# Slot-to-token table by one-hot matmuls and gathers per block, in place of 64 scatters

## The chip, the cores and the metric

The kernel runs on one core of a Trainium2 chip. The metric is the device time of one execution in microseconds (us); lower is better. Engines are called PE (TensorE), DVE (VectorE), ACT (ScalarE), POOL (GpSimd) and SP (SyncE, which here only issues DMAs).

## The reference

All data are float32: 8 sequences of 512 rows, 128 features, so 4096 tokens in 32 tiles of 128.

```python
xn = layernorm(x)
q, k, v = xn @ Wq, xn @ Wk, xn @ Wv        # 16 query heads, 8 key heads, width 8
a_dot = softmax(q k^T / sqrt(8)) @ v       # per head, 512 x 512 scores
sigma_q = elu(q)
a_mem = (sigma_q @ memory) / (sigma_q @ memory_norm)
s = a_dot * (1 - w) + a_mem * w            # w = sigmoid(memory_weight)
top2, idx = top_k(xn @ router_w.T, 2)      # 8 experts
gate = softmax(top2)
y = sum_k gate[k] * (gelu(xn @ w1[idx[k]].T + b1) @ w2[idx[k]].T + b2)   # 128 -> 512 -> 128
out = x + s * silu(y)
```

## The kernel before

**Front.** xn is computed and turned, and the router's logits come with the values. DVE picks the two experts of each token and works out, for each of the 8192 pairs of a token and an expert, a slot: a row in a list that is ordered by expert and filled up to halves of 256 rows. `expert_of` says which expert each half belongs to. Twenty blocks (`BLOCKS`) of 512 slots follow from it. SP has meanwhile written zero rows with the token number of a padding row to all slots of `x_slots` in DRAM (20 stores, L392). POOL puts gate and token number beside each row of `xn` and scatters the 4096 rows twice by `slots`, 64 indirect DMAs of 128 rows each (L566). The second half of them comes after the first has landed.

**The memory loop.** While POOL scatters, eight memory steps, one for each sequence, make the queries, the keys and the memory term. PE multiplies by `wqp` (L923) and `wkp` (L927), ACT copies and rounds them to q_split and k_split (L648, L653) and prepares elu (L651 to L656), DVE takes the remainders (`q_lo`, L783; `k_lo`, L786), the memory's quotient (L792, L795) and sigma (L803, L808), PE multiplies sigma by the memory (L940), and SP stores q_split and k_split to DRAM (L403, L407), from where they are loaded in another layout. ACT may overwrite a buffer of q_split only when its store of two steps earlier has landed. DVE's order in a step is `q_lo`, `k_lo`, quotient, sigma. When DVE has finished all steps (`mem_used`), PE begins the main loop.

**The main loop.** All engines run through the same 272 steps k, from -13 (`-LEAD`) to 258 (the code's `slot(k)`; they are called steps here, since a slot is also a row of the expert list). Each engine issues its part of step k in order. In step k, PE computes two score tiles for the maxima of pair k+13 (L976), DVE reduces them (L821, 2 x 128x512), PE computes two score tiles of pair k (L982), ACT takes the exponential (L673), and PE multiplies by the values every second step (L1038, 8 matmuls). Every 8 steps the maxima are turned (L989, L828, L830) and an output is divided (L996, L835, L839). Three PSUM banks stand between PE and DVE, three between PE and ACT.

The expert blocks are laid into these steps: block n begins at k = 21 + 10 n (`MOE_FIRST`, `MOE_STEP`). Its 512 rows are turned in that step (`turn_rows`, L1004), the hidden layer is 16 matmul records in the next (`hidden`, L1015, with DVE's bias additions L845), the gelu 10 steps later (L665), and the four parts of the result every second step from k + 12 (`result`, L1026, 32 records a block; L854). The last result falls in step 226. POOL multiplies by the gate and scatters the rows to `y_tokens` (L573, L578, four indirect DMAs a block). SP loads a block's weights, rows and second weights in `first_part`, `rows_part` and `second_part`. From step 230 on y is loaded again and the output is put together.

Of the kernel before, what the change touches and what calls it, by code (L numbers as in the profile page):

```python
# [31 lines left out]
F32 = mybir.dt.float32  # L32
# [7 lines left out]
P = 128  # L40
# [9 lines left out]
HS = BS // 2  # L50
HALVES = (TOP * BATCH * SEQ + EXPERTS * (HS - 1)) // HS
BLOCKS = (HALVES + 1) // 2
FILLS = BATCH * SEQ // HS
GATE, TOKEN = DM, DM + 1
# [17 lines left out]
MOE_FIRST, MOE_STEP = 21, 10  # L72
# [9 lines left out]
C_ALL = C_PAD + 4  # L82
# [39 lines left out]
def block_at(k, offset):  # L122

    n = (k - MOE_FIRST - offset) // MOE_STEP
    return n if (k - MOE_FIRST - offset) % MOE_STEP == 0 and 0 <= n < BLOCKS else None
# [6 lines left out]
def gelu_at(k):  # L132
    return block_at(k, MOE_STEP + 1)


def result_at(k):

    last = k - (MOE_FIRST + MOE_STEP * BLOCKS + 2)
    if 0 <= last < 4:
        return BLOCKS - 1, last  # L140
    for q in range(4):
        n = block_at(k, MOE_STEP + 2 + 2 * q)
        if n is not None and n < BLOCKS - 1:
            return n, q
    return None


def first_part_at(k):

    for n in range(BLOCKS):  # L150
        t = MOE_FIRST + MOE_STEP * n - 5
        if k == t - (t - 6) % 8:
            return n
    return None


def rows_part_at(k):

    for n in range(BLOCKS):
        t = MOE_FIRST + MOE_STEP * n - 3  # L160
        if k == t - (t - 6) % 8:
            return n
    return None


def second_part_at(k):

    for n in range(BLOCKS):
        t = MOE_FIRST + MOE_STEP * n - 1
        if k == t + (6 - t) % 8:  # L170
            return n
    return None
# [44 lines left out]
def build(nc, x, wq, wk, wv_router, mem_block, mem_weight, w_experts, b1_experts, b2_experts, consts_in, out):  # L217
    ctx = ExitStack()
    with ctx:
# [3 lines left out]
        def sem(name):  # L223
# [3 lines left out]
        x_slots = nc.dram_tensor("x_slots", [BLOCKS * BS, XW], F32, kind="Internal").ap()  # L227
# [18 lines left out]
        pad_no = consts[:, C_PAD:C_PAD + 4]  # L246
        xs = sb("xs", [P, TILES, DM])
# [15 lines left out]
        pads = sb("pads", [P, 4, XW])  # L263
# [25 lines left out]
        y_ids = sb("y_ids", [P, 2, 4], U32)  # L289
# [19 lines left out]
        gates = sb("gates", [P, 2, TILES])  # L309
# [3 lines left out]
        slots = sb("slots", [P, 2, TILES], U32)  # L313
# [11 lines left out]
        zeros_stored = sem("zeros_stored")  # L325
# [8 lines left out]
        gates_ready, gate_placed, slots_ready, experts_ready = (  # L334
            sem(k) for k in ("gates_ready", "gate_placed", "slots_ready", "experts_ready"))
        scattered = [sem("scattered0"), sem("scattered1")]
# [19 lines left out]
        y_ids_ready, y_gated, y_stored = (sem(k) for k in ("y_ids_ready", "y_gated", "y_stored"))  # L356
        pads_set = sem("pads_set")
# [9 lines left out]
        x_slot_blocks = x_slots.rearrange("(n h p q) d -> n p h (q d)", h=2, p=P, q=2)  # L367
# [14 lines left out]
        def _(sp):  # L382
# [7 lines left out]
            sp.wait_ge(pads_set, 2)  # L390
            for n in range(BLOCKS):
                sp.dma_start(x_slot_blocks[n], pads[:].rearrange("p (h q) d -> p h (q d)", h=2)).then_inc(zeros_stored, 16)  # L392
# [3 lines left out]
            sp.dma_start(q_rows[:, HL:HL + 2], q_stack[:, 0:2].bitcast(F32)).then_inc(zeros_stored, 16)  # L396
# [46 lines left out]
            def rows_part(n):  # L443

                if n == 0:
                    for k in range(2):
                        sp.wait_ge(scattered[k], 16 * TILES)
                if n >= 4:
                    sp.wait_ge(y_gated, n - 3)
                sp.dma_start(x_rows[:, n % 4].rearrange("p (h q) d -> p h (q d)", h=2), x_slot_blocks[n])\  # L450
                  .then_inc(rows_in[n % 4], 16)

            def second_part(n):

# [669 lines left out]
```

## Time and profile before

| | |
|---|---|
| median of 3 runs | 645.6 us (645.24 to 645.63) |
| profiled execution: its own time | 643.68 us |
| profiled execution: span of the trace | 641.9 us |
| mean granted PE clock | 0.922 of full |
| busy: PE, DVE, ACT, POOL | 81%, 79%, 67%, 34% |
| first L976 of the main loop | 88.1 us |

The span is what the trace covers. The table's shares are averages over stages that differ: in the front much waits for DMA, and in the main loop PE is busy nearly always.

### The profile page before, as it was taken

What the parts mean: (1) busy time and instruction counts of PE and PEld (TensorE: products, weight loads), DVE (VectorE), ACT (ScalarE), POOL (GpSimd) and SP (SyncE); (2) the same over time, 40 slices, a digit from 0 to 9 for tenths busy, and PEclk for the clock granted to TensorE, in tenths of its full rate; (3) what the DMA queues carried; (4) which work ended last, traced back from release to release, by engine and by line L of the source; (5) the groups of instructions that cost most, each with busy time, mean ns of one, the idle gap of its engine ahead of it and who ended that gap; (6) DMA issues with size and microseconds to landing.
All of it is one profiled execution on the core that took longest, in us unless ns stands there. A gap on an engine that the chain in (4) does not pass through costs nothing.

```text
span 641.9 us, 11134 instructions
## 1 busy us (share of the span) xinstructions
PE 519.5 (81%) x3444; PEld 267.1 (42%) x3444; DVE 506.3 (79%) x1084; ACT 431.5 (67%) x723; POOL 219.1 (34%) x270
## 2 busy tenths in 40 slices
PE   0837645777999999999999999999999999685675
PEld 0713221223555455545545455545545455241121
DVE  5687768898888988888888988888888888678661
ACT  2634411675887778877887788777877788757552
POOL 3407757740033123321233123321233123324450
PEclk9977965999999999999999999999999999989555
DMA  9906653234314443234431344322543314108240
GB/s 266 267 2 187 213 166 101 71 103 110 101 49 134 106 134 106 61 114 127 122 110 55 97 139 130 101 68 68 157 119 94 83 49 140 38 23 214 59 115 16
DMA packets 69800, 70.85 MB, mean 110 GB/s; under 512 B 15984, under 2 KB 49008, under 8 KB 69744
## 3 DMA queue, kind: packets, MB, share of 16 engines
q1 hardware_dynamic: 65136, 60.65, 33.5%
q0 software_dynamic: 4608, 9.51, 4.5%
q8 instruction: 28, 0.46, 0.3%
q14 instruction: 28, 0.23, 0.1%
HBM read 45.85 MB, written 23.74 MB: 108 GB/s over the span
## 4 chain that ended last, share of the span: by engine, by line
PE 54%; DVE 14%; ACT 14%; issue 6%; DMA 4%; SPq 4%; POOL 3%; DVEq 0%; ACTq 0%; POOLq 0%
PE ps L1038 16%; PE ps L976 15%; PE ps L1026 11%; DVE neg_max L821 8%; PE ps L1015 3%; ACT h_f L665 3%; PE ps L996 3%; ACT L666 3%; ACT L665 3%; DMA k_rows<-k_split 2%; ACT probs L673 2%; SPq L489 2%; PE ps L982 1%; PE ps L913 1%; DMA y_tokens<-y_rows,y_ids 1%
## 5 line engine op out<-in xcount | busy, mean ns | idle before, releaser
L673 ACT ACTIVATE probs<-ps 128x512 f32<-128x512 f32 x512 | 278.1, 596 | 150.3 <-PE ps L982 150.2
L821 DVE TENSOR_REDUCE neg_max<-ps 128x1 f32<-128x512 f32 x512 | 329.5, 685 | 51.9 <-PE ps L976 39.6
L976 PE MATMUL ps<-k_rot,q_stack 32*128 32x512 f32 x512 | 134.2, 517 | 63.0 <-DVE neg_max L821 41.9
L1038 PE MATMUL ps<-probs,v_pair 128*32 128x512 f32 x1024 | 145.1, 640 | 1.2 <-ACT probs L673 1.2
L982 PE MATMUL ps<-q_stack,k_rot 32*128 32x512 f32 x512 | 133.7, 518 | 4.7 <-ACT probs L673 4.7
L976 PEld LDWEIGHTS ps<-k_rot,q_stack 32*128 32x128 f32 x512 | 51.3, 190 | 182.4 <-DVE neg_max L821 123.1
L1026 PE MATMUL ps<-scratch,h_f 128*128 128x128 f32 x640 | 93.6, 290 | 0.5
L578 POOL DMA_INDIRECT y_tokens<-y_rows,y_ids x80 | 78.3, 978 | 33.4 <-issue 18.3
L1026 PEld LDWEIGHTS ps<-scratch,h_f 128*128 128x128 f32 x640 | 78.3, 193 | 23.3 <-issue 15.9
L1015 PE MATMUL ps<-x_cols,scratch 128*128 128x256 f32 x320 | 78.7, 389 | 0.0
L845 DVE TENSOR_TENSOR h_f<-ps,bias 128x512 f32<-128x512 f32 x80 | 55.1, 688 | 29.4 <-PE ps L1015 29.4
L596 POOL TENSOR_TENSOR att<-att,o_tmp 128x128 f32<-128x128 f32 x31 | 14.5, 467 | 170.2 <-DVE o_tmp L839 169.9
L566 POOL DMA_INDIRECT x_slots<-xn,slots x64 | 63.1, 985 | 19.6 <-issue 18.9
L1015 PEld LDWEIGHTS ps<-x_cols,scratch 128*128 128x128 f32 x320 | 57.6, 190 | 25.4 <-DVE h_f L845 12.6
L982 PEld LDWEIGHTS ps<-q_stack,k_rot 32*128 32x128 f32 x512 | 49.3, 189 | 18.4 <-ACT probs L673 13.8
L572 POOL CAST y_ids<-x_rows 128x4 uint32<-128x4 f32 x20 | 3.8, 188 | 128.0 <-DVE y_rows L854 128.0
L665 ACT ACTIVATE h_f<-h_f 128x2048 f32<-128x2048 f32 x20 | 38.2, 1911 | 0.2
L1038 PEld LDWEIGHTS ps<-probs,v_pair 128*32 128x32 f32 x1024 | 20.7, 110 | 31.3 <-issue 15.0
L665 ACT ACT_TABLE_LOAD x20 | 25.7, 1283 | 0.4
L666 ACT ACT_TABLE_LOAD x20 | 25.7, 1283 | 0.4
L854 DVE TENSOR_TENSOR y_rows<-ps,b_rows 128x128 f32<-128x128 f32 x80 | 22.6, 282 | 4.2 <-PE ps L1026 3.7
L996 PE MATMUL ps<-consts,pv_sb 128*128 128x128 f32 x128 | 21.8, 296 | 3.9 <-DVE y_rows L854 0.9
(101 smaller groups left out, 390.2 us busy)
## 6 DMA issues: line engine op xcount, KB each, us to landing
scratch<-in_w_experts SPq DMA_DIRECT2D x80, 256.0 KB, 2.7
x_slots<-pads SPq DMA_DIRECT2D x20, 260.0 KB, 5.3
x_rows<-x_slots SPq DMA_DIRECT2D x20, 260.0 KB, 3.0
q_stack<-q_rows SPq DMA_DIRECT2D x128, 36.0 KB
q_rows<-q_split SPq DMA_DIRECT2D x16, 256.0 KB
b_rows<-in_b_experts SPq DMA_DIRECT2D x40, 64.0 KB, 3.5
xs<-in_x SPq DMA_DIRECT2D x8, 256.0 KB, 4.8
k_rows<-k_split SPq DMA_DIRECT2D x16, 128.0 KB
```

What stands on the lines that cost most here:

```text
L566: pool.indirect_dma_start(out=x_slots, out_offset=bass.IndirectOffsetOnAxis(ap=slots[:, k, t:t + 1], axis=0), in_=xn[:, t, :], in_offset=N ...
L578: pool.indirect_dma_start(out=y_tokens, out_offset=bass.IndirectOffsetOnAxis(ap=y_ids[:, n % 2, q:q + 1], axis=0), in_=y_rows[:, q, :], in ...
L665: A.activation(h, h, ACT.Gelu).then_inc(gelu_ready, 1)
L666: A.activation(warm[:, 0:1], eps[:], ACT.Exp)
L673: A.activation(probs[:, t % 8, :], ps[:, scalar_bank("exp", t), :], ACT.Exp, scale=SCALE)\
L821: V.tensor_reduce(neg_max[:, u % 2, 4 * j + c:4 * j + c + 1], ps[:, vector_bank("maxima", t), :], AX.X, ALU.max, negate=True).then_inc(vec ...
L845: V.tensor_tensor(h_f32[:, n % 2, f, :].rearrange("p (h s) -> p h s", h=2), ps[:, vector_bank("hidden", n, f), :].rearrange("p (h s) -> p ...
L976: T.matmul(ps[:, vector_bank("maxima", 2 * i + j - j0), :], q_stack[r, u % 4, P * c:P * (c + 1)], k_rot[r, u // 2 % 3, :], start=True, sto ...
L982: T.matmul(ps[:, scalar_bank("exp", 2 * k + j - j0), :], k_rot[r, u // 2 % 3, P * c:P * (c + 1)], q_stack[r, u % 4, :], start=True, stop=T ...
L1015: ins = T.matmul(ps[:, vector_bank("hidden", n, f), r], w1[:, n % 2, h, P * f:P * (f + 1)], x_cols[:, r], start=True, stop=True)
L1026: ins = T.matmul(ps[:, 3, 0:DM], h_f32[:, n % 2, f, P * q:P * (q + 1)], w2[:, n % 2, q // 2, P * f:P * (f + 1)], start=(f == 0), stop=(f = ...
L1038: ins = T.matmul(ps[32 * j:32 * j + 32, 7, :], v_pair[:, u // 2 % 2, c, VW * j:VW * j + 32], probs[:, 4 * (c % 2) + j, :], start=(c == 0), ...
```

## The change

Nothing is scattered before the main loop any more. SP stores `xn`, with the gate and a gate step beside each row, in token order to `xn_rows` (one DMA of 2.1 MB). In each of the eight memory steps DVE builds two one-hot tiles for 8 of the 64 slot columns, of the slot's high part (8 x 80 elements) and of its low part (8 x 128 elements); POOL multiplies the first by the token number (8 x 80 elements, in place); PE adds 8 matmuls of 128x128 by 128x80 into one PSUM bank. After the loop that bank holds for each of the 10240 slots its token number (plus 1), or zero. Six small DVE operations turn it into `ids`, and PE's main loop waits for them (`ids_ready`). For each block POOL then gathers 512 rows of `xn_rows` with four indirect DMAs, 6 steps ahead of the block. The zero stores, the 64 scatters, and SP's loads of rows are gone. POOL works out the gate of a row from `second` and the gate step with two small operations a block.

Block n begins at `START[n]`, which is -7, 3, 15, 27, 37, 49, ... 197, 209 (steps of 10 or 12); the last gelu (k = 222) and the last result (k = 226) stay where they were.

```diff
-MOE_FIRST, MOE_STEP = 21, 10
+START = [-7 + 10 * n + 2 * (7 * n // 10) for n in range(BLOCKS + 1)]
...
-            for n in range(BLOCKS):
-                sp.dma_start(x_slot_blocks[n], pads[:].rearrange("p (h q) d -> p h (q d)", h=2)).then_inc(zeros_stored, 16)
...
+            sp.wait_ge(gates_ready, 2)
+            sp.dma_start(xn_rows.rearrange("(t p) d -> p t d", p=P), xn[:]).then_inc(xn_stored, 16)
...
                 if n == 0:
                     sp.wait_ge(experts_ready, 1)
+                    sp.wait_ge(sigma_ready, BATCH)
...
-            def rows_part(n):
...
             for k in range(2):
                 sp.wait_ge(rows_stored[k], 16 * ROW_STORES * BATCH // 2)
+            first_part(0)
...
-            pool.memset(pads[:], 0.0).then_inc(pads_set, 1)
-            pool.wait_ge(pads_set, 1)
-            pool.wait_ge(in_w, 16 * W_LOADS)
-            pool.tensor_copy(pads[:, :, TOKEN], pad_no).then_inc(pads_set, 1)
...
-                for t in range(TILES):
-                    pool.indirect_dma_start(out=x_slots, out_offset=bass.IndirectOffsetOnAxis(ap=slots[:, k, t:t + 1], axis=0),
-                                            in_=xn[:, t, :], in_offset=None).then_inc(scattered[k], 16)
+            for c in range(BATCH):
+
+                pool.wait_ge(high_ready, c + 1)
+                k, t = c * TABLE // TILES, slice(c * TABLE % TILES, c * TABLE % TILES + TABLE)
+                pool.tensor_tensor(high_hot[:, c % 2], high_hot[:, c % 2],
+                                   token_no[:, k, t].unsqueeze(2).to_broadcast([P, TABLE, TILES_OUT]), ALU.mult).then_inc(hot_ready, 1)
+
+            pool.wait_ge(ids_ready, 1)
+            pool.wait_ge(xn_stored, 16)
+
+            def gather_rows(n):
+
+                if n >= 4:
+                    pool.wait_ge(y_gated, n - 3)
+                for q in range(4):
+                    pool.indirect_dma_start(out=x_rows[:, n % 4, q, :], out_offset=None, in_=xn_rows,
+                                            in_offset=bass.IndirectOffsetOnAxis(ap=ids[:, 0, 4 * n + q:4 * n + q + 1], axis=0))\
+                        .then_inc(rows_in[n % 4], 16)
...
-            V.tensor_copy(slots[:], slot_f[:]).then_inc(slots_ready, 1)
+            link(V.tensor_copy(slot_i[:], slot_f[:]))
+            link(V.tensor_scalar(slot_i[:], slot_i[:], P - 1, None, ALU.bitwise_and))
+            link(V.tensor_copy(slot_low[:], slot_i[:]))
+            V.tensor_tensor(slot_high[:], slot_f[:], slot_low[:], ALU.subtract).then_inc(slots_ready, 1)
...
+                    if st >= 2:
+                        dve.wait_ge(table_psum, b - 1)
+                    low, high = [P, TABLE, P], [P, TABLE, TILES_OUT]
+                    V.tensor_tensor(high_hot[:, st % 2], high_no.unsqueeze(1).to_broadcast(high),
+                                    high_all[:, bass.ts(b, TABLE)].unsqueeze(2).to_broadcast(high), ALU.is_equal)\
+                     .then_inc(high_ready, 1)
+                    V.tensor_tensor(low_hot[:, st % 2], low_no.unsqueeze(1).to_broadcast(low),
+                                    low_all[:, bass.ts(b, TABLE)].unsqueeze(2).to_broadcast(low), ALU.is_equal)\
+                     .then_inc(low_ready, 1)
                     dve.wait_ge(q_act_ready, b * 3 + 1)
...
+                    c = b - 1
+                    pe.wait_ge(low_ready, b)
+                    pe.wait_ge(hot_ready, b)
+                    for t in range(TABLE):
+                        ins = T.matmul(ps[:, 4, 0:TILES_OUT], low_hot[:, c % 2, t, :], high_hot[:, c % 2, t, :],
+                                       start=(c == 0 and t == 0), stop=(c == BATCH - 1 and t == TABLE - 1))
+                    ins.then_inc(table_psum, 1)
...
             pe.wait_ge(mem_used, BATCH)
+            pe.wait_ge(ids_ready, 1)
             for k in range(-LEAD, LAST):
                 slot(k)
```

## Rows read from the trace of the kernel before

**Rows 1.** Busy time by stretch (stretch, then PE, PEld, DVE, ACT, POOL; clock, DMA).

```profile
70.00:80.00 10.00, 6.18 (x24) 2.76 (x24) 7.05 (x15) 5.18 (x10) 7.55 (x9) 1.00 0.68 213
91.00:110.00 19.00, 9.83 (x27) 3.55 (x27) 15.78 (x27) 0.35 (x1) 11.29 (x14) 0.50 0.41 120
130.00:142.00 12.00, 8.62 (x73) 2.78 (x69) 11.22 (x21) 9.08 (x17) 5.87 (x8) 1.00 0.40 116
200.00:300.00 100.00, 93.50 (x671) 51.13 (x670) 84.70 (x161) 79.78 (x128) 29.01 (x39) 1.00 0.41 114
```

**Rows 2.** Timeline of DVE in the memory loop (start, us, instruction, idle before).

```profile
71.53 0.69 DVE L783 TENSOR_TENSOR q_split<-ps,q_split 128x512 fp32r<-128x512 f32 x1 [1.45 <-ACT scratch L651]
...
76.51 0.69 DVE L783 TENSOR_TENSOR q_split<-ps,q_split 128x512 fp32r<-128x512 f32 x1 [1.22 <-ACT scratch L651]
...
79.45 0.69 DVE L808 SCALAR_TENSOR_TENSOR scratch<-ps,scratch 128x512 f32<-128x512 f32 x1
```

**Rows 3.** The waits, longest first (total us, times, longest).

```profile
ACT q_split L648 <- DMA k_rows<-k_split: 14.3, 6, 3.0
```

**Rows 4.** Timeline of DVE around the slot numbers.

```profile
39.38 0.42 DVE L742 TENSOR_TENSOR probs<-consts,top_f 128x256 f32<-128x256 f32 x1
39.72 0.42 DVE L743 TENSOR_TENSOR probs<-consts,top_f 128x256 f32<-128x256 f32 x1
...
47.64 0.19 DVE L773 CAST slots<-slot_f 128x64 uint32<-128x64 f32 x1
47.76 0.69 DVE L783 TENSOR_TENSOR q_split<-ps,q_split 128x512 fp32r<-128x512 f32 x1
```

**Rows 5.** Timeline of PE in the front and at the main loop's start.

```profile
31.45 1.97 PE L913 MATMUL ps<-wvr,xnT 128*128 128x80 f32 x16
...
55.62 1.16 PE L940 MATMUL ps<-memb,scratch 128*128 128x130 f32 x8 [0.19 <-DVE scratch L808]
...
84.81 2.10 PE L940 MATMUL ps<-memb,scratch 128*128 128x130 f32 x8 [3.46 <-DVE scratch L808]
88.12 0.79 PE L976 MATMUL ps<-k_rot,q_stack 32*128 32x512 f32 x2 [1.21 <-DVE att L795]
```

**Rows 6.** Timeline of ACT: the standard deviations of the layernorm.

```profile
16.68 0.32 ACT L620 ACTIVATE std<-mv,eps 128x32 f32<-128x32 f32 x1
```

**Rows 7.** Timeline of PE: the turned maxima of two units, 8 steps apart.

```profile
128.59 0.28 PE L989 MATMUL ps<-consts,neg_max 128*16 128x128 f32 x1
...
140.50 0.28 PE L989 MATMUL ps<-consts,neg_max 128*16 128x128 f32 x1
```

**Rows 8.** Timeline of DVE: maxima of steps 51 and 53; block 3 begins at 51.

```profile
202.68 1.29 DVE L821 TENSOR_REDUCE neg_max<-ps 128x1 f32<-128x512 f32 x2 [0.43 <-PE ps L976]
...
210.18 1.29 DVE L821 TENSOR_REDUCE neg_max<-ps 128x1 f32<-128x512 f32 x2
```

**Rows 9.** The chain that ended last: gelus of blocks 2 and 6, a scatter's landing.

```profile
204.33 1.28 ACT L665
...
286.93 1.28 ACT L665
...
578.24 2.98 DMA y_tokens<-y_rows,y_ids
```

**Rows 10.** Timeline of DVE: one step before the exponentials begin.

```profile
106.44 1.29 DVE L821 TENSOR_REDUCE neg_max<-ps 128x1 f32<-128x512 f32 x2 [0.28 <-PE ps L976]
```

**Rows 11.** Timeline of POOL: one of the 64 scatters.

```profile
50.44 0.96 POOL L566 DMA_INDIRECT x_slots<-xn,slots  x1 [0.30 <-issue]
```

**Rows 12.** Timeline of DVE and POOL at the end, operations that overlap.

```profile
602.62 1.19 POOL L608 TENSOR_TENSOR xnT<-xnT,xn 128x512 f32<-128x512 f32 x1
602.67 1.69 DVE L866 SCALAR_TENSOR_TENSOR xnT<-xn,xnT 128x512 f32<-128x512 f32 x1
...
606.57 0.68 DVE L866 SCALAR_TENSOR_TENSOR xnT<-xn,xnT 128x512 f32<-128x512 f32 x1
606.73 0.83 POOL L596 TENSOR_TENSOR att<-att,o_tmp 128x128 f32<-128x128 f32 x1 [0.42 <-DVE o_tmp L839]
```

More of the change, by code:

```diff
@@ L122, in block_at @@
 def block_at(k, offset):
-    n = (k - MOE_FIRST - offset) // MOE_STEP
-    return n if (k - MOE_FIRST - offset) % MOE_STEP == 0 and 0 <= n < BLOCKS else None
+    return START.index(k - offset) if k - offset in START[:BLOCKS] else None
 def hidden_at(k):
@@ L132, in gelu_at @@
 def gelu_at(k):
-    return block_at(k, MOE_STEP + 1)
+    return START.index(k - 1) - 1 if k - 1 in START[1:] else None
 def result_at(k):
-    last = k - (MOE_FIRST + MOE_STEP * BLOCKS + 2)
-    if 0 <= last < 4:
-        return BLOCKS - 1, last
+    if 0 <= k - START[BLOCKS] - 2 < 4:
+        return BLOCKS - 1, k - START[BLOCKS] - 2
     for q in range(4):
-        n = block_at(k, MOE_STEP + 2 + 2 * q)
-        if n is not None and n < BLOCKS - 1:
-            return n, q
+        n = block_at(k, 2 + 2 * q)
+        if n is not None and n >= 1:
+            return n - 1, q
     return None
 def first_part_at(k):
-    for n in range(BLOCKS):
[L151 to L160, printed above, removed]
+    for n in range(1, BLOCKS):
+        t = START[n] - 5
         if k == t - (t - 6) % 8:
@@ L441, in first_part, with second_part @@
                       .then_inc(w1_in[n % 2], 16)
-            def rows_part(n):
+            def second_part(n):
                 if n == 0:
[L446 to L453, printed above, removed]
+                    sp.wait_ge(mem_psum, BATCH)
                 if n >= 2:
@@ L489, in slot @@
                             sp.dma_start(tiles[:, b * TPB:(b + 1) * TPB, :], y_token_tiles[i, b]).then_inc(y_in[b], 16)
[L490 removed]
+                for part, n in ((first_part, first_part_at(k)), (second_part, second_part_at(k))):
                     if n is not None:
@@ L608, in slot @@
                     pool.tensor_tensor(y_first[:, r, :], y_first[:, r, :], y_second[:, r, :], ALU.add).then_inc(f_sum, 1)
-            for k in range(LAST):
+            for k in range(-LEAD, LAST):
                 slot(k)
@@ L691, in slot @@
                     A.activation(y_second[:, r, :], y_first[:, r, :], ACT.Tanh).then_inc(f_tanh, 1)
-            for k in range(LAST):
+            for k in range(-LEAD, LAST):
                 slot(k)
@@ L749, in _ @@
             dve.wait_ge(tgap_ready, 1)
-            link(V.tensor_scalar(gates[:, 0, :], tgap[:], 0.25, 0.25, ALU.mult, ALU.add), wait=False)
-            V.tensor_scalar(gates[:, 1, :], tgap[:], -0.25, 0.25, ALU.mult, ALU.add).then_inc(gates_ready, 1)
+            V.tensor_scalar(xn[:, :, GATE], tgap[:], 0.25, 0.25, ALU.mult, ALU.add).then_inc(gates_ready, 1)
+            V.tensor_scalar(xn[:, :, GATE_STEP], tgap[:], -0.5, None, ALU.mult).then_inc(gates_ready, 1)
             dve.wait_ge(sums_psum, 1)
```

99 lines of the change are left out of this document (62 added, 37 removed).

## The prediction

> **What bounds the kernel now.** I read the busy time by stretch first [rows 1]. From 200 to 300 us PE is busy 93.5% and DVE 84.7%: with expert blocks in the steps PE sets the pace. From 130 to 142 us, the same steps without an expert block, DVE has 94% and PE 72%: there DVE sets the pace. From 91 to 110 us only maxima are made; PE's granted clock is 0.50 of full, that is 1.2 GHz, and PE and DVE take turns. In the memory loop (70 to 80 us) nobody is full: DVE 71%, PE 62%. Then the timeline of DVE, for the rhythm of the memory loop [rows 2]: `q_lo` starts 4.98 us after the one before, but sigma, the last operation of a step, ends 3.6 us after its `q_lo` began (79.45 + 0.69 - 76.51). The rest is idle time before `q_lo`, and the waits say what for: ACT's q_split needs the store of two steps before (14.3 us in six waits) [rows 3]. So DVE has 1.2 to 1.4 us to spare in each of the 8 memory steps, and no more. The scatters of POOL, whose rows block 0 needs at step 21, run beside all this, and nothing on the path waits for them but that block.
>
> **The front: one-hot tiles on DVE.** Each memory step gets two new DVE operations ahead of `q_lo`, of 640 and 1024 elements a partition. The price per element: 128x256 took 0.42 us and 128x512 took 0.69 [rows 4], so 1.05 ns an element; started back to back, the 256 take 0.34 [rows 4]. That gives 0.34 + 384 x 1.05 ns = 0.74 us and 0.34 + 768 x 1.05 ns = 1.15 us, together 1.9. A memory step then holds 3.6 + 1.9 = 5.5 us of DVE work. The idle 1.4 us is used up, and DVE becomes the bound: ACT's wait for the store allows 4.98, which is less than 5.5. Before, the 8 steps took from 47.76 [rows 4] to the last sigma, on which PE's last L940 starts at 84.81 [rows 5]: 37.0 us. Afterwards 8 x 5.5 = 44.0, +7.0. I add 1.5 for the first steps, where PE begins at its lower clock after an idle stretch and has more to do in each step than before. **+8.5 us.**
>
> PE's 8 new matmuls a step are 16 records like L913's: 1.97 us at the full clock, and 1.97 x 2.10 / 1.16 = 3.6 at half, by the two L940 [rows 5]. PE had 6.2 us of work in 10 us [rows 1], 3.1 a step; with 2.0 it has 5.1 of 5.5, at the full clock still under DVE, and they stand behind L940 where only q(b+1) waits for them. At half clock PE would need some 9.5 a step (5.1 x 1.85) and would be the bound. I take the full clock, which a PE at 62% kept from 70 to 80 us [rows 1]. Both ends stay for the range.
>
> POOL's multiplication of the 640 elements needs the first tile, finishes while DVE does `q_lo` and `k_lo`, and PE wants it only in the next step: nothing. Whether it collides with DVE is the first rival.
>
> **The front: smaller pieces.** The slot numbers end with four small linked operations in place of one cast; one such (0.19 us [rows 4]) costs about 0.23 with its link: +0.8. The memsets of POOL begin 6 us sooner, as `pads` and its wait are gone, so that ACT's standard deviation (16.68 [rows 6]), which its chain of table loads and the `ones` held up, starts on DVE's variances; these end some 0.4 us sooner by the end of their rows (16.2): -0.4. SP now waits for the gates ahead of its stores, but its next store would wait for `k_lo` in any case; the 2.1 MB store of xn begins with the gates, an estimated 6 us before the slot numbers at 47.64, takes 10 us at the 213 GB/s of the memory loop [rows 1], and is over by 52, when the first store of q_split is issued (47.64 + 0.8 + 1.9 + 1.3 for `q_lo` and `k_lo` = 51.6). Nothing. The zero stores and 64 scatters had their DMA time beside work: their end brings nothing.
>
> **The front: its tail.** Before, PE's last L940 took 2.10 (half clock), then two DVE operations, and L976 began at 88.12: 3.3 us after sigma [rows 5]. Now: L940 at full clock 1.16, the table's matmuls 1.97, six DVE operations of 80 columns at 0.23 = 1.4, and 0.3 for three hand-overs: 4.8. **+1.5** (+4 if PE runs at half clock).
>
> The main loop so begins 8.5 + 0.8 - 0.4 + 1.5 = 10.4 us later, at 98.5 us.
>
> **The main loop.** Is the work in steps k cheaper where it now lies? Eight steps without a block take 140.50 - 128.59 = 11.9 us, 1.49 each [rows 7]. Steps 51 and 52, in which block 3 is turned and its hidden layer made, take 210.18 - 202.68 = 7.50 [rows 8] against 3.0 of two plain ones: the hidden part costs 4.5 on top. A whole block period of 10 steps is (286.93 - 204.33) / 4 = 20.65 us [rows 9], so the four result parts and the rest cost only 20.65 - 14.9 - 4.5 = 1.25. Spreading the blocks adds plain steps between them, which cost 1.49 (or a little less: between two result steps an empty one is 1.43, by the starts of the maxima there), and takes the same number of plain steps of 1.49 away ahead of the blocks. That is no gain: 28 x 0.05 = 1.4 at most, left out. The one thing that moves out of a stage is block 0's turning and hidden layer, to steps -7 and -6. It saves 4.5 where it was. In its new place PE takes turns with DVE at half clock, a step is 1.29 + 0.28 = 1.57 [rows 10], and if all of the 4.5 is PE's and runs at half clock it is 4.5 x 2.10 / 1.16 = 8.2 [rows 5]: cost 4.5 to 8.2. PE's clock may in return stay full in some of these 16 steps; 1.57 against 1.49, and 2.6 more where the exponentials begin, read off the timeline as 26.5 us for steps -13 to 2 against 23.8: at most 2.7 back. Net -2.7 to +3.7; I take **+1**.
>
> The gathers: 4 x (0.96 + 0.30) = 5.0 us of POOL for a block [rows 11] and 3.0 to land [rows 9], beside the same for the scatter to `y_tokens`: 13 of 20 us, hidden. Only block 0's is close: issued when the main loop begins, landed 8.3 us later, and wanted at step -7, after 6 steps of 1.57 and the scores, 10.2 us. Hidden by 2 us; at full clock, by none. Removed from SP: a load a block, nothing waited for it. The end of the kernel, from step 221 on, is as before.
>
> **Sum.** 10.4 + 1 = +11.4 us. The profiled span goes from 641.9 to 653.3, the execution from 643.68 to 655.1; the runs' median is 1.9 above the profiled execution, so 645.6 + 11.4 = **657 us**. A difference of less than 0.2% (1.3 us) is called none.
>
> **The rivals.**
> First, DVE's low tile and POOL's product exclude each other. Of operations with two inputs in SBUF, one waits: L866 at 602.67 took 1.69 instead of 0.68 while POOL's L608 ran, and POOL's L596 took 0.83 behind L866 [rows 12]. If POOL gets in ahead of the low tile, each step is longer by its 640 elements, 1.19 x 640 / 512 = 1.5 us, 8 x 1.5 = +12: 669 us. Against it: the low tile is issued behind the high one at once, while POOL needs the high one's semaphore; who comes first keeps the other out, and then it is POOL that waits, which costs nothing.
> The Trainium skill (SBUF — State Buffer, "Who interferes with whom") has this as a rule: a DVE instruction with two SBUF inputs and a GpSimd instruction that reads SBUF exclude each other for a whole instruction, and the issue order decides. The trace agrees; by the rule too the low tile goes first.
>
> Second, PE at half clock in the memory loop: 8 x (7 to 9.5 - 5.5), 12 us or more and 2.5 in the tail: 670 us.
>
> Third, on the other side: the wider spacing pays. If PE is the bound among blocks, an added plain step costs there only PE's 8.62/8 = 1.08 us [rows 1] in place of 1.49: 28 x 0.41 = -11.5, and with the full clock in the first 16 steps -2.7 more: 643 us. It decides where an added step costs less than 1.49 - 11.4/28 = 1.08. Against it stand the empty steps between result steps, which cost 1.43 already.
>
> Fourth, between: the front is shorter than its DVE sum (no stall at its start, full clock in the first steps): 650 us.
>
> **Chances.** Forecast 0.58 (652 to 662), collision 0.10, half clock 0.07, between 0.12, spacing pays 0.13, of which 0.08 ends faster by over 0.2%, 0.03 within it and 0.02 slower. The range leaves out the spacing case and the ends of the others. Range 649 to 670; the likeliest case's own is 652 to 662. Faster 0.08, same 0.03, slower 0.89.
>
> **What would show it.** Starts of `q_lo` in memory steps 5.5 us apart with no idle time on DVE; the low tile at 1.2 us (2.7 if POOL goes first); first L976 near 98.5 us; from there to step 221 as long as before, within 3 us; steps 51 and 52 still 7.5; the added steps 1.4 to 1.5 each. I am wrong if `q_lo` is late for another reason (a store of q_split behind that of xn), if PE's clock is half in the memory loop, or if an added step costs near 1.1.

## The result, and the profile after

The changed kernel takes 652.5 us (median of 10 executions, 646.99 to 656.88), the kernel before 645.6 (10 beside them on the same chip): a ratio of 1.0095, 95% interval 1.0064 to 1.0126. (The ratio leaves out one execution of each, the longest, 656.88 and 654.96, in which the chip was in a slower state.) It is slower, by 6 to 7 us where 11.4 were forecast; 652.5 lies in the range and at the lower edge of the likeliest case. The profiled execution took 651.02 us, its span 649.0 against 641.9, so 7.1 us longer. Where they are:

| | before | after | measured | forecast |
|---|---|---|---|---|
| first tile (before: first `q_lo`) | 47.76 | 48.85 | +1.1 | +0.4 |
| from there to PE's last memory matmuls | 37.05 | 45.01 | +8.0 | +8.5 |
| from there to the first scores for maxima | 3.31 | 4.28 | +1.0 | +1.5 |
| first maxima to maxima of step 218 | 459.53 | 459.50 | 0.0 | +1 |
| from there to the end of the span | 93.4 | 90.8 | -2.6 | 0 |

(The third row begins 10.0 us later on PE and 9.7 later on DVE, since PE's first two matmuls took 0.49 instead of 0.79.)

DVE's timeline after, at the end of the slot numbers and at the starts of three memory steps, answers to [rows 4]:

```profile
47.90 0.19 DVE L778 CAST slot_i<-slot_f 128x64 int32<-128x64 f32 x1
...
48.85 0.82 DVE L794 TENSOR_TENSOR h_f<-consts,slot_high 128x640 f32<-128x640 f32 x1
...
53.24 0.81 DVE L794 TENSOR_TENSOR h_f<-consts,slot_high 128x640 f32<-128x640 f32 x1
...
59.54 0.82 DVE L794 TENSOR_TENSOR h_f<-consts,slot_high 128x640 f32<-128x640 f32 x1 [0.81 <-PE ps L983]
```

And in the middle of the memory loop, in place of [rows 2]:

```profile
71.81 0.81 DVE L794 TENSOR_TENSOR h_f<-consts,slot_high 128x640 f32<-128x640 f32 x1
72.55 1.22 DVE L797 TENSOR_TENSOR x_rows<-consts,slot_low 128x1024 f32<-128x1024 f32 x1
73.68 0.68 DVE L804 TENSOR_TENSOR q_split<-ps,q_split 128x512 fp32r<-128x512 f32 x1
...
76.76 0.69 DVE L829 SCALAR_TENSOR_TENSOR scratch<-ps,scratch 128x512 f32<-128x512 f32 x1
77.36 0.81 DVE L794 TENSOR_TENSOR h_f<-consts,slot_high 128x640 f32<-128x640 f32 x1
```

The steps are 5.55 us apart and DVE goes from one operation to the next: the 1.45 and 1.22 us of idle time that stood ahead of `q_lo` are gone. The busy time by stretch (columns as in [rows 1]) says the same: DVE 9.75 of 10 us in the memory loop. With expert blocks in the steps PE has a little less to do in 100 us than before, POOL, which now gathers and scatters, a half more (45.20 against 29.01):

```profile
70.00:80.00 10.00, 9.26 (x55) 6.00 (x55) 9.75 (x17) 5.22 (x10) 3.92 (x2) 1.00 0.53 159
...
200.00:300.00 100.00, 91.76 (x662) 49.25 (x654) 84.68 (x159) 79.48 (x129) 45.20 (x58) 1.00 0.36 100
```

POOL's timeline has the product in the same memory step. It begins when the high tile ends (71.81 + 0.81) but takes 2.17 us: it ends 1.1 us after the low tile's own end at 73.77, so it seems to stand still until then. The low tile takes its 1.22:

```profile
72.71 2.17 POOL L550 TENSOR_TENSOR h_f<-h_f,consts 128x640 f32<-128x640 f32 x1 [3.37 <-DVE h_f L794]
```

PE's timeline, for the table's matmuls early and late and for the tail (with [rows 5]):

```profile
55.84 3.54 PE L983 MATMUL ps<-h_f,x_rows 128*128 128x80 f32 x16
...
93.86 1.16 PE L976 MATMUL ps<-memb,scratch 128*128 128x130 f32 x8 [2.50 <-DVE scratch L829]
94.85 1.91 PE L983 MATMUL ps<-h_f,x_rows 128*128 128x80 f32 x16
98.14 0.49 PE L1019 MATMUL ps<-k_rot,q_stack 32*128 32x512 f32 x2 [1.38 <-issue]
```

PE in step -6, where block 0's hidden layer now is. It begins at the half clock; the granted clock goes to full at 113.0, 3.2 us into it. Below it the same work of a later block, cut in two, all at the full clock:

```profile
109.81 5.26 PE L1058 MATMUL ps<-x_cols,scratch 128*128 128x256 f32 x16
...
178.11 1.03 PE L1058 MATMUL ps<-x_cols,scratch 128*128 128x256 f32 x4
...
180.07 2.86 PE L1058 MATMUL ps<-x_cols,scratch 128*128 128x256 f32 x12
```

Last, a place that neither part of the change touches. SP issues 16 loads of y (L482), and behind them the two stores of the maxima's rows (L462), for which PE then waits. The first two of SP's 16 loads, the last, both stores, and PE's next matmul:

```profile
588.65 0.42 SPq L482 DMA_DIRECT2D xnT<-y_tokens  x1
589.12 0.50 SPq L482 DMA_DIRECT2D xn<-y_tokens  x1
...
600.88 0.84 SPq L482 DMA_DIRECT2D xn<-y_tokens  x1
601.76 0.86 SPq L462 DMA_DIRECT2D q_stack<-m_hi  x1
602.67 0.53 SPq L462 DMA_DIRECT2D q_stack<-m_lo  x1
```
```profile
606.66 0.79 PE L1019 MATMUL ps<-k_rot,q_stack 32*128 32x512 f32 x2 [7.89 <-DMA q_stack<-m_lo]
```

The kernel before has the same stall (its PE timeline):

```profile
598.03 0.80 PE L976 MATMUL ps<-k_rot,q_stack 32*128 32x512 f32 x2 [7.88 <-DMA q_stack<-m_lo]
```

### The profile page after: what moved, and what is told of

It is laid out like the page before. It is cut to its first block, busy times and chain, and to the rows that moved or that the text cites. A ratio compares the mean times of both kernels' runs of the same rounds, so it can differ in the third digit from the quotient of the medians.

```text
span 649.0 us, 11452 instructions
## 1 busy us (share of the span) xinstructions
PE 531.3 (82%) x3572; PEld 282.9 (44%) x3572; DVE 522.2 (80%) x1109; ACT 431.9 (67%) x723; POOL 254.1 (39%) x308
## 4 chain that ended last, share of the span: by engine, by line
PE 57%; ACT 15%; DVE 14%; issue 7%; SPq 3%; DMA 2%; POOL 2%; DVEq 0%; ACTq 0%; POOLq 0%
PE ps L1081 15%; PE ps L1019 15%; PE ps L1069 12%; DVE neg_max L857 6%; ACT h_f L670 3%; ACT L671 3%; ACT L670 3%; PE ps L1058 3%; PE ps L1039 3%; ACT probs L678 3%; SPq L482 2%; PE ps L1047 1%; PE ps L949 1%; PE ps L983 1%; ACT x_cols L691 1%
## 5 line engine op out<-in xcount | busy, mean ns | idle before, releaser
L1019 PE MATMUL ps<-k_rot,q_stack 32*128 32x512 f32 x512 | 132.8, 511 | 62.2 <-DVE neg_max L857 35.3
L1081 PE MATMUL ps<-probs,v_pair 128*32 128x512 f32 x1024 | 142.8, 631 | 1.2 <-ACT probs L678 1.2
L580 POOL DMA_INDIRECT y_tokens<-y_rows,ids x80 | 79.0, 987 | 23.9 <-issue 18.3
L561 POOL DMA_INDIRECT x_rows<-xn_rows,ids x80 | 76.8, 960 | 28.6 <-issue 21.6
L1058 PE MATMUL ps<-x_cols,scratch 128*128 128x256 f32 x320 | 80.1, 395 | 0.0
L576 POOL TENSOR_TENSOR y_rows<-y_rows,y_gate 128x512 f32<-128x512 f32 x20 | 20.8, 1040 | 65.5 <-DVE y_rows L890 65.3
L1081 PEld LDWEIGHTS ps<-probs,v_pair 128*32 128x32 f32 x1024 | 20.6, 110 | 30.9 <-issue 15.7
L550 POOL TENSOR_TENSOR h_f<-h_f,consts 128x640 f32<-128x640 f32 x8 | 17.3, 2164 | 39.1 <-DVE h_f L794 39.1
L691 ACT COPY x_cols<-ps 128x512 f32<-128x512 f32 x20 | 11.9, 596 | 19.6 <-PE ps L1047 19.6
## 6 DMA issues: line engine op xcount, KB each, us to landing
xn_rows<-xn SPq DMA_DIRECT2D x1, 2080.0 KB, 13.1
```

What stands on the lines that cost most here:

```text
L561: pool.indirect_dma_start(out=x_rows[:, n % 4, q, :], out_offset=None, in_=xn_rows, in_offset=bass.IndirectOffsetOnAxis(ap=ids[:, 0, 4 * n ...
L580: pool.indirect_dma_start(out=y_tokens, out_offset=bass.IndirectOffsetOnAxis(ap=ids[:, 1, 4 * n + q:4 * n + q + 1], axis=0), in_=y_rows[:, ...
L1019: T.matmul(ps[:, vector_bank("maxima", 2 * i + j - j0), :], q_stack[r, u % 4, P * c:P * (c + 1)], k_rot[r, u // 2 % 3, :], start=True, sto ...
L1058: ins = T.matmul(ps[:, vector_bank("hidden", n, f), r], w1[:, n % 2, h, P * f:P * (f + 1)], x_cols[:, r], start=True, stop=True)
L1081: ins = T.matmul(ps[32 * j:32 * j + 32, 7, :], v_pair[:, u // 2 % 2, c, VW * j:VW * j + 32], probs[:, 4 * (c % 2) + j, :], start=(c == 0), ...
```

## The experiments

Each was compared with the kernel before on its own chip; "first maxima" is the start of DVE's first maxima, a "step" the time between the starts of two steps' maxima. Lines after an edit shift by a few. Apart from the two kernels "before", "low tile twice" and the three with 16-bit tiles, the rows have the changed kernel's front unaltered. With its first profile these are eight profiles of one front, and their first maxima lie between 94.0 and 99.4 us, so a few us in that column are not yet a difference between kernels.

| kernel | median us | ratio to before | first maxima | step -13 to 217 |
|---|---|---|---|---|
| before | 645 | 1 | 88.95 | 458.0 |
| changed, again | 651.2 | 1.0105 (1.005 to 1.016) | 98.0 | 459.8 |
| blocks at old places | 657.0 | 1.0204 (1.0145 to 1.0264) | 94.4 | 470.0 |
| the same, again | 655.5 | 1.0145 (1.0103 to 1.0188) | 94.0 | 459.2 |
| block 0 alone early | 654.7 | 1.0134 (1.0093 to 1.0176) | 99.4 | 460.7 |
| blocks 0 and 1 early | 651.7 | 1.0088 (1.0055 to 1.0121) | 95.2 | 459.1 |
| low tile twice | 668.5 | 1.0367 (1.0311 to 1.0423) | 117.0 | |
| 16-bit tiles | 648.4 | 1.0067 (1.0035 to 1.0099) | 95.1 | 457.8 |
| changed, loads of y split | 644.5 | 0.9967 (0.9932 to 1.0003) | 98.5 | 459.9 |
| before, loads of y split | 638.9 | 0.9903 (0.9872 to 0.9935) | 89.5 | 459.2 |
| tight blocks | 641.2 | 0.9932 (0.9898 to 0.9965) | 98.5 | |
| 16-bit tiles, loads split | 639.9 | 0.9929 (0.9904 to 0.9954) | 95.0 | 458.2 |
| 16-bit tiles, tight blocks | 638.0 | 0.9887 (0.9856 to 0.9918) | 96.6 | |

**The changed kernel again.**

> The changed kernel once more, as the anchor of this group. Its first ten times spread over 10 us (647.0 to 656.9) where those of the kernel before spread over 4, so its place on this chip is wanted. Theory (the front pays, the main loop is neutral): first maxima of the main loop at 98.6 us give or take the clock of TensorE in the first memory steps, ratio 1.006 to 1.013.

It took 651.2 us, ratio 1.0105, with the first maxima at 98.0, all as expected. But the 98.0 is made up otherwise than the 98.6 of the first profile: the memory steps are 1.9 us shorter, and from PE's last memory matmuls to the first scores it took 6.8 us instead of 4.3, as the granted clock had fallen to half at 89.8 us.

### Does the place of the blocks matter?

**All blocks at their old places**, the rest of the change kept:

```diff
-START = [-7 + 10 * n + 2 * (7 * n // 10) for n in range(BLOCKS + 1)]
+START = [21 + 10 * n for n in range(BLOCKS + 1)]
```

> The changed kernel with its blocks back at steps 21 + 10 n; table, gathers and front stay. Theory: where the blocks lie is worth nothing, so the time stays within 0.3% of the changed kernel (649 us span, from the first maxima to step 217 458 us as in both kernels); block 0's hidden part then costs 4.3 to 4.5 at step 22 instead of 4.3 at step -6. Rival (the spacing pays, up to 11.5 us, and hides the front's cost): 5 to 11 us slower than the changed kernel, 655 to 660 us span.

It took 657.0 us, 6 more than the changed kernel. Its main loop is 12 us longer up to step 217, and all of it lies in steps 3 to 18: steps 7 and 8 took 1.61 and 2.63, against 1.31 and 1.46 in the kernel before. The busy time by stretch shows why, in three rows from 126 us: PE busy 8.1 to 8.3 of 10 us at a granted clock of 0.50, 1.2 GHz:

```profile
126.00:136.00 10.00, 8.14 (x39) 2.57 (x40) 6.37 (x11) 5.94 (x12) 0.00 (x0) 0.50 0.08 22
136.00:146.00 10.00, 8.32 (x40) 2.01 (x42) 6.25 (x14) 4.52 (x10) 4.45 (x5) 0.50 0.11 28
146.00:156.00 10.00, 8.32 (x44) 2.34 (x36) 6.18 (x11) 5.35 (x10) 0.40 (x1) 0.50 0.16 43
```

The kernel before has the very same attention steps there and had the full clock from step 3 on. Three runs were made to tell whether the blocks decide this. `START` was `[-7] + [21 + 10 * n for n in range(1, BLOCKS + 1)]`, then `[-7, 3] + [21 + 10 * n for n in range(2, BLOCKS + 1)]`, and then all blocks at the old places once more.

> The changed kernel with block 0 alone at its new place (-7); blocks 1 to 19 lie where they lay before (31, 41, ..., 211). The run with all blocks at the old places had PE at the half clock up to step 19 and took 657.0 us, the changed kernel 651.2. The theory that PE's work in steps -13 to 20 decides when its full clock comes: block 0's hidden layer at -6 is made at the half clock and is too little by itself; its results at 5, 7, 9 and 11 are more work in steps that PE already binds, so the full clock comes between steps 5 and 12, and the median falls to 653 to 655 us. The rival: the placement doesn't matter to the clock, it comes at chance; then the median is at 651 to 652 or at 657 for reasons that the trace shows elsewhere (the full clock at step 3 or at step 19).

> The same with blocks 0 and 1 at their new places (-7 and 3), blocks 2 to 19 at their old ones (41, ..., 211). The theory: block 1's hidden layer at step 4 is the work that brings the full clock in the changed kernel (there the steps are at full clock from step 5 on), so this one goes as the changed kernel does, 651 to 652 us, although 18 of 20 blocks lie where they lay before. The rival, that the wider spacing of the later blocks is worth something at full clock: then it stays at 655 us or more.

> The changed kernel with all blocks at their old places once more. Its first profile had PE at the half clock up to step 19, the kernel before, with the same steps, up to step 2 or 4. The theory that the full clock comes at chance while there is no expert block, and that a block's work ends the wait: another execution can have it anywhere between steps 3 and 20; each two steps at the half clock cost 4.24 us in place of 2.8, so executions should lie between 647 (at once) and 660 us (step 19), median 652 to 657. The rival, that the changed front leaves something behind that holds the clock down in this placement: again the half clock up to step 19, and all executions near 657 us.

With block 0 alone early the full clock came at step 7; with two, in step 4, inside block 1's hidden layer (the step took 7.11 us). This kernel has 18 of 20 blocks at their old places and is as fast as the changed one. The wider spacing of the later blocks is therefore worth nothing: 459.1 us up to step 217, where the changed kernel's two profiles have 458.0 and 459.8. The changed kernel's own steps say it too: from the start of one block to the next, 10 steps take 20.5 to 20.6 us and 12 steps 23.3 to 24.0, so an added step costs some 1.5 us, as a plain one does. The repeat of the old places shows the clock's part: the same program now had the full clock from step 5 on, and took 459.2 us up to step 217 instead of 470.0:

```profile
126.00:136.00 10.00, 7.47 (x65) 2.41 (x64) 9.25 (x17) 7.76 (x16) 1.62 (x2) 1.00 0.07 21
136.00:146.00 10.00, 7.33 (x64) 2.32 (x56) 9.23 (x18) 7.39 (x15) 3.14 (x4) 1.00 0.29 71
146.00:156.00 10.00, 8.52 (x53) 4.52 (x53) 7.83 (x14) 4.77 (x9) 4.21 (x6) 1.00 0.33 88
```

The two profiled executions took 660.44 and 650.30 us. So in plain steps the moment of the full clock differs from execution to execution (the 12 executions of this kernel lie between 649.92 and 663.87 us, with mean granted clocks of 0.920 to 0.911 in the faster half and down to 0.901 in the slower), and what a block does in these steps can be counted. In all ten profiles with block 0 at step -7 the granted clock goes to full inside its hidden layer in step -6, 2.1 to 5.0 us after it began, and falls again in step -3 or -2; in the four profiles without a block there it stays at half until step 2 at least. In the nine with block 1 at step 3 the full clock, which then stays, comes in step 3 (five of them) or step 4 (four); without it, it came at steps 3, 5, 5, 7 and 19. So a block's matmuls bring the full clock in step -6. For block 1 it is likely and not shown, since kernels without it mostly had the full clock by step 7 as well. My rival, that the changed front holds the clock down, has fallen. What decides the moment in a plain step, no run here shows; and the intervals of the runs with one and two early blocks overlap, so that their order rests on the steps in the traces and not on the medians.

### Tiles on DVE, and the port

**The low tile twice**: a second copy of it into other memory, between the high and the low tile of each step.

```diff
+                    if st >= 2:
+                        dve.wait_ge(extra_ready, b - 1)
+                    V.tensor_tensor(extra[:, st % 2], low_no.unsqueeze(1).to_broadcast(low),
+                                    low_all[:, bass.ts(b, TABLE)].unsqueeze(2).to_broadcast(low), ALU.is_equal)\
+                     .then_inc(extra_ready, 1)
```

> The changed kernel with the low one-hot tile (128x1024) built twice in each memory step, the second time into a buffer that nobody reads. Theory: VectorE is the bound of a memory step, so each of the 8 steps is longer by 1.15 to 1.2 us: first maxima of the main loop 9.2 to 9.6 us later, at 108, and the span 658. Rival (TensorE, with 4.8 us of work in a step of 5.55, or a store sets the step): the first 0.7 us a step of it are hidden or more, 4 us later or less.

The first maxima came at 117.0 and not at the expected 108: 18.4 us later than in the changed kernel, twice what the tile's own 1.14 us (from its start to the next operation's) makes. The step is 7.75 us long, which is the 5.55 of before, the 1.14, and 1.06 more. Nothing of the tile was hidden, so DVE does set the step, and the expectation's rival has fallen; the 1.06 it had left out. DVE's timeline in one step (the added tile is L801), and POOL's:

```profile
87.33 0.81 DVE L796 TENSOR_TENSOR h_f<-consts,slot_high 128x640 f32<-128x640 f32 x1
88.06 1.22 DVE L801 TENSOR_TENSOR h_f<-consts,slot_low 128x1024 f32<-128x1024 f32 x1
89.20 2.28 DVE L804 TENSOR_TENSOR x_rows<-consts,slot_low 128x1024 f32<-128x1024 f32 x1
...
95.08 0.82 DVE L796 TENSOR_TENSOR h_f<-consts,slot_high 128x640 f32<-128x640 f32 x1
```
```profile
88.23 2.17 POOL L552 TENSOR_TENSOR h_f<-h_f,consts 128x640 f32<-128x640 f32 x1 [5.58 <-DVE h_f L796]
```

POOL's product becomes ready in the first low tile and ends at 90.40; the second, the same operation, takes 2.28 instead of 1.22. POOL had waited, got in between two DVE operations issued back to back, and DVE then waited for it. This is the first rival's collision: 1.06 us a step, against 1.5 forecast for it. In the changed kernel the operation after the low tile, `q_lo` (L804), has one input in PSUM and takes its usual 0.68 us while POOL's product runs, so there it costs nothing. The rule that the prediction weighed, in the Trainium skill (SBUF — State Buffer, "Who interferes with whom"), agrees with these times: two SBUF inputs exclude POOL's reads for a whole instruction (POOL behind the first low tile, the second behind POOL), one does not (`q_lo`), and issue order decides. What the trace adds is that an order that is harmless for one DVE operation isn't for a second behind it.

**16-bit tiles**, with the element order turned so that the inner step is 1, numbers to compare with written out over the tile, and the token number in two parts that 16 bits hold:

```diff
-                    low, high = [P, TABLE, P], [P, TABLE, TILES_OUT]
+                    low, high = [P, P, TABLE], [P, TILES_OUT, TABLE]
...
-                    V.tensor_tensor(low_hot[:, st % 2], low_no.unsqueeze(1).to_broadcast(low),
-                                    low_all[:, bass.ts(b, TABLE)].unsqueeze(2).to_broadcast(low), ALU.is_equal)\
+                    V.tensor_tensor(low_hot[:, st % 2], low_wide[:],
+                                    low_all[:, bass.ts(b, TABLE)].unsqueeze(1).to_broadcast(low), ALU.is_equal)\
                      .then_inc(low_ready, 1)
...
-                        ins = T.matmul(ps[:, 4, 0:TILES_OUT], low_hot[:, c % 2, t, :], high_hot[:, c % 2, t, :],
+                        ins = T.matmul(ps[:, 4, 0:2 * TILES_OUT], low_hot[:, c % 2, :, t], token_hot[:, c % 2, :, :, t],
```

> The changed kernel with the one-hot tiles in bfloat16, laid out so that every operand has step 1, the token number in two exact parts (multiples of 64, and the rest; 160 columns in place of 80), which one more addition joins. It computes the same table. Theory: if the two tiles take about half (0.4 and 0.6 us) a memory step has 4.6 us of VectorE work and is bounded by the store's wait of 5.0 again, so the first maxima come at 98.6 - 8 x 0.6 = 94 and with one-pass matmuls in the tail 1.5 sooner, at 92.5; span 643. Rival one (the tiles keep their rate of 1.05 ns an element): GpSimd's two products of 640 elements make no difference either, and only the tail is shorter: 97. Rival two (GpSimd's two products, 2.6 to 3.5 us, exclude VectorE's two-input operations): some steps longer than 5.5.

648.4 us, and the first maxima 3.5 us sooner than in the changed kernel's profile, at 95.1 and not at the expected 92.5. Of the 3.5 only 1.3 are the tiles', for PE's clock rose earlier too. With the full clock in the early steps, the float32 front takes 42.9 us from its first tile to PE's last memory matmuls (three profiles) and this one 40.6; and its tail is longer, 5.3 us against 4.3, where 1.5 less was expected: the table's matmuls now take 2.48 us instead of 1.91, and two more DVE operations follow. The tiles together are 0.87 us shorter a step, but the step only 0.2 to 0.4 (5.14 to 5.37 us), as a new bound lies right under DVE's. DVE's timeline, with idle time ahead of `q_lo` (L821) again, and PE's, whose items (these three and the multiplication by `wkp`) follow each other without a gap:

```profile
73.70 0.48 DVE L811 TENSOR_TENSOR high_hot<-high_wide,slot_high 128x640 bf16<-128x640 bf16 x1
74.10 0.68 DVE L814 TENSOR_TENSOR low_hot<-low_wide,slot_low 128x1024 bf16<-128x1024 bf16 x1
75.16 0.69 DVE L821 TENSOR_TENSOR q_split<-ps,q_split 128x512 fp32r<-128x512 f32 x1 [0.38 <-ACT scratch L672]
```
```profile
74.78 1.16 PE L995 MATMUL ps<-memb,scratch 128*128 128x130 f32 x8
75.78 2.48 PE L1002 MATMUL ps<-token_hot,low_hot 128*128 128x160 bf16 x8
78.09 1.04 PE L978 MATMUL ps<-xnT,wqp 128*128 128x512 f32 x2
```

The tile's fall from 1.22 to 0.68 us fits a rule of the Trainium skill (VectorE: DVE Perf Modes, "What auto-detection actually checks"): an operation with two tensor inputs doubles its rate only where every tensor is 16 bits wide with step 1, hence the turned order. Width and order were changed together, so that no run here tells them apart.

### The stall at the end

The loads of y in other groups, in the changed kernel and in the one before:

```diff
-RELOAD, FINAL = 230, 238
+RELOAD, FINAL = 230, 242
+LOADS = {230: (0, 1, 2), 237: (3, 4, 5, 6, 7)}
...
-                if k in (RELOAD, RELOAD + 4):
-                    for b in range(k - RELOAD, k - RELOAD + 4):
+                if k in LOADS:
+                    for b in LOADS[k]:
```

> The changed kernel, with the 16 loads of y in other groups: batches 0 to 2 at step 230 (6 loads), batches 3 to 7 at step 237 (10 loads) instead of 8 and 8 at steps 230 and 234; the final part begins at step 242 instead of 238. The theory on the tail: in step 239 the PE waits 7.9 us for the stack's maxima rows only because SP is still issuing loads of y, so this stall has nothing to do with where the blocks lie. Expected: step 239 falls from 8.7 us to 1.5 to 2.5, the ratio to before goes from 1.010 to about 1.000, some 646 us. The rival: the wait is for DMA bandwidth (the loads move 268 GB/s while it lasts) or the final part is bound by PE's half clock after it anyway; then the time taken away in step 239 comes back by the end, and the kernel stays at 650 to 652 us.

> The kernel before with the same edit of the loads of y and the same later start of the final part. The theory: the stall of step 239 is in both kernels, so this one gains as much as the changed one does, 5 to 7 us, to some 639 us (ratio 0.990), and the distance between the two stays at 6 to 7 us. The rival: in the kernel before POOL, PE and the final part meet differently, and the gain is under 2 us here; then the change would have made the stall removable.

Step 239 fell from 8.66 us to 1.31 in both. By the medians the changed kernel gained 6.7 us (651.2 to 644.5) and the kernel before 6.3 (645.2 to 638.9), by the ratios 1.4% and 1.0%; the distance between the two stays 4 to 6 us. So the stall is both kernels' own, and neither rival held. The edit also begins the final part 4 steps later, and no run has the one without the other. In the kernel before with split loads SP stores the maxima's rows ahead of the second group of loads (SP's timeline), and PE's later matmuls wait for nothing but DVE:

```profile
584.90 0.54 SPq L490 DMA_DIRECT2D xn<-y_tokens  x1
589.29 0.53 SPq L470 DMA_DIRECT2D q_stack<-m_hi  x1
589.87 0.53 SPq L470 DMA_DIRECT2D q_stack<-m_lo  x1
590.45 0.45 SPq L490 DMA_DIRECT2D xnT<-y_tokens  x1
```
```profile
592.73 0.49 PE L977 MATMUL ps<-k_rot,q_stack 32*128 32x512 f32 x2 [0.84 <-DVE neg_max L822]
```

**Tight blocks**: what the table makes possible and the change doesn't use. `START` is `[-7 + 10 * n for n in range(BLOCKS + 1)]`, the loads of y come at steps 213 and 221, the final part from 242.

> The changed kernel with all blocks 10 steps apart from -7 on, so that the last block begins at 183 and not at 209, and all results are there 26 steps sooner; y is loaded at steps 213 and 221, and the final part begins at 242. This uses what the table makes possible. My theory of the main loop: the spacing is neutral, so steps -13 to 217 take 458 us as in the changed kernel (first maxima 98 to 99 us, step 217 at 556 to 558), and only the loads' place counts: the same gain as with the split loads, some 646 us. The rival, that wider spacing pays: with the spacing gone the main loop up to step 217 is 5 us or more longer than 458. A second rival: plain steps after 200 let PE's granted clock fall, and the last part gets longer by 3 us or more, 649 us.

**Both gains, and all of them.** The 16-bit tiles with the split loads, and with the tight blocks:

> The changed kernel with both: one-hot tiles in 16-bit floats and contiguous (as in the run before, about 3 us sooner) and the loads of y split over steps 230 and 237 with the final part from 242. The theory: both gains are on different stretches of the path and add up, 3 + 5 to 7 us below the changed kernel: 642 to 644 us, ratio 0.995 to 0.998, which is faster than before, but not than before with the split loads alone. The rival: what the front gains is lost again at the end, by a clock that falls there; then 646 us.

> The changed kernel with all that paid: 16-bit contiguous one-hot tiles, blocks 10 steps apart from -7 on, y loaded at steps 213 and 221, final part from 242. The theory: the front's 3 us and the 3 us that the tight blocks gave against the split loads alone (641.2 against 644.5) lie on different stretches, and add up: 638 us, ratio 0.988 to 0.990, level with the kernel before with split loads (638.9). The rival: with the blocks early, plain steps after 200 hold PE at a lower clock at the end, and the sum stays at 640 us or more.

The expectation for the tight blocks was partly ill put: up to step 217 they have done more work, so that stretch can't be compared. Up to step 241, when all blocks are done in each kernel, it is 503.4 us from the first maxima, 506.2 in the changed kernel with split loads, and 505.2 in the one before with split loads; with 16-bit tiles it is 501.1 against 503.0. Tight blocks with the loads of y at 213 and 221 so cost nothing and gain 2 to 3 us; since both were changed, the gain can't be put down to the spacing alone. The 16-bit tiles with split loads took 639.9 us, less than the expected 642 to 644; their interval overlaps that of the changed kernel with split loads. The last kernel takes 638.0 us, ratio 0.9887 (0.9856 to 0.9918): it beats both kernels of this study, and stands level with the kernel before with its loads split (0.9903), from which the interval doesn't tell it.

## Why the prediction was right, point by point

- **Memory steps.** Two tiles of 0.74 and 1.15 us were forecast by elements; from start to start they took 0.74 and 1.13, steps of 5.5 were forecast and 5.55 measured. DVE became the bound, as said. The first step is shorter (4.39 from 48.85 to 53.24; it has no quotient), which the 8 x 5.5 left out. The next two took 6.30 and 6.73, and the 1.5 us for PE's start at its lower clock measured 2.1: DVE waited 0.81 us for the table's matmuls (3.54 us at half clock, 3.6 forecast), and 1.1 for `q_lo`. In the repeat of the old places PE was at 0.82 of its clock from 50 to 60 us instead of 0.50, these two steps took 5.40 and 5.54, and nothing was lost. So +8.0 is this execution's: in the seven other profiles of the same front the row is +5.9 to +6.6. That it comes so near to +8.5 is in part luck: the forecast counted the first step 1.1 us too long, and its clock term came in full in this execution alone.
- **Slot numbers.** From the first of the four small operations to the tile it is 0.95 us, where the one cast took 0.12 up to `q_lo`: +0.83, forecast +0.8. The standard deviations ended sooner as forecast (L625 at 16.21, with [rows 6] 16.68), but the slot numbers came 0.26 later, not 0.4 sooner. PE began its router matmuls 0.5 us sooner but went to the full clock 1.0 us later (27.7 against 26.6): L949 took 1.83 us at 25.51, where L913 took 1.33 at 25.98 before. The step "std sooner, -0.4" failed, since it left the clock out. In the repeat of the old places the full clock came at 22.8 (L949 1.09 us at 22.65), and the slot numbers were done 2.5 us sooner, at 45.38. So the front's length varies by 5 us from execution to execution, in step with PE's clock: first maxima between 94.0 and 99.4 in eight profiles of the same front. The forecast 98.5 lies at the long end of them. The store of `xn` took 13.1 us and not 10, and landed at 55.1, after the first stores of q_split had been issued; DVE waited for none of it.
- **Tail.** +1.0, forecast +1.5; PE kept the full clock there. In four of the seven other profiles of this front it had fallen to half by 92 us, and the tail took 6.8 us, +3.5, which is the forecast's case of half clock (+4).
- **Main loop.** 0.0 against +1. Block 0's hidden layer made its step 5.87 us, 4.3 over a plain one, where the forecast took 4.5 at full clock to 8.2 at half. The half clock did not hold through it: the full clock came 3.2 us into the layer. When it comes sets the step: 5.34 us where it came after 2.1 us (16-bit tiles, tight blocks), 5.87 after 3.2, 6.51 after 4.5 (the changed kernel's second profile), 6.74 after 4.9 (two early blocks). The kernel before had its lasting full clock at step 3 (and at step 5 in the profile with split loads, 459.2 us up to step 217), so the 0.0 is itself good to some 2 us only. The sign "steps 51 and 52 still 7.5" was ill chosen, since no block begins at 51 any more; steps 49 and 50, with block 5, took 7.7.
- **End.** -2.6, not forecast. 1.0 of it lies between step 218 and the stall's end, 1.5 behind, where PE had the full clock for 10.2 of the last 42.3 us, against 3.4 of 43.9 before. No experiment was made on it; it is of the size by which executions differ (89.9 to 93.7 us from step 218 on in the changed kernel and the seven others of this table with the loads of y where they were). It is more than half of the distance between 11.4 forecast and 7.1 measured; the term "the end is as before" missed it, and why stays open.
- **Rivals.** The collision didn't happen in the changed kernel, and does as soon as a second such operation follows. (The 1.85 in the half clock rival is 1.81 by its own rows, 2.10 / 1.16; nothing hangs on it.) PE at half clock through the memory loop was seen in no run: from 70 to 90 us the granted clock was 0.91 or more in all twelve traces with the table. Spacing paid nothing. The case between, a front shorter than its DVE sum, did occur: in three of the eight profiles, with the full clock from 53 to 54 us, the first maxima came at 94.0 to 95.2, and two of these executions took 649.2 and 650.3. Whether the changed kernel's best, 646.99, was one of this kind no trace shows.
- The sentence that proved too narrow is that the placement of the blocks is neutral. At the full clock it is. But with the same front and the old places the median of 12 executions is 655.6 us, 10 over the kernel before, where the changed kernel's 16 have 651.6, 6 to 7 over it. So early blocks are worth some 4 us. That they are worth it by bringing the full clock sooner fits the profiles (10.8 us hang on that clock between the two of the old places), but the traces of single executions don't prove it for the medians. The front costs +5.1 to +10.5 us, by execution, where +10.4 was forecast.

## What to carry to other kernels

Count a new operation against the idle time of the engine in the stage where it lands, not in the kernel: here 1.9 us a step met 1.4 of slack, became the bound, and a cheaper form of it ran into PE's bound 0.2 to 0.4 us below. Where scatters lay hidden beside a loop, taking them away brings nothing by itself; using the earlier result, with tight blocks and earlier loads of y, brought 2 to 3 us. Before a front is compared by one profile, look at PE's clock in it: here it moved the same front by 5 us. And read the queue of the engine that only issues DMAs: 16 loads issued ahead of two small stores that the path needs cost both kernels 6 us, about as much as the change itself.

## What the runs showed of the hardware that was not expected

- The same program with the same data has PE's full clock from step 5 in one execution and from step 19 in another (granted clock 0.50 up to 156 us, with PE busy 8.1 to 8.3 of 10 us from 126 on): 10.8 us of 470.
- A POOL operation that waits behind one DVE operation with two SBUF inputs gets in ahead of the next one, although DVE issues it back to back: 2.28 us in place of 1.22.
- The full clock came during block 0's hidden layer (16 records of 128x256) in ten of ten profiles that have it in step -6, and was gone by step -1; in the four without it there, PE was at half clock in all these steps.
- Issuing a load takes SP 0.42 to 0.60 us for the first six and 0.72 to 1.87 for the other ten, while earlier ones are under way: 13.1 us for 16.
